# Making the allowed mask of each graph on VectorE instead of GpSimd, with the orders of all engines redone

### Which function is being tuned?

```python
allowed = (adj > 0) | (jnp.swapaxes(adj, 1, 2) > 0) | eye
scores = jnp.einsum('bhqd,bhkd->bhqk', q * scale, k)
scores = jnp.where(allowed[:, None], scores, -jnp.inf)
attn = jax.nn.softmax(scores, axis=-1)
ctx = jnp.einsum('bhqk,bhkd->bhqd', attn, v)
...
x = _layernorm(x + layer0(x, adj)); x = _layernorm(x + layer1(x, adj))
x = _layernorm(x + layer2(x, adj)); x = _layernorm(x + layer3(x, adj))
```

### What does the change do?

The piece `allowed` goes from GpSimd's list to VectorE's (as `next.allowed`), with the same operation, operands and waits. All lists are written anew; below are the parts that concern `allowed`, the first masks and the load of graph 1's input, and the rest are shifts of pieces by a few places.

```diff
 DVE_PROGRAM
-    ... attn.S.19@0 late.rel_mask.0@0 attn.S.20@0 attn.S.21@0 ...
+    ... attn.S.19@0 late.rel_mask.0@0 attn.S.20@0 next.allowed.0@0 attn.S.21@0 ...
-    ... attn.S.31@0 next.barred.0@1 next.barred.1@1 next.barred.2@1 attn.S.0@1 ...
+    ... attn.S.27@0 next.barred.0@1 attn.S.28@0 ... attn.S.31@0 next.barred.1@1 next.barred.2@1 attn.S.0@1 ...
-    ... attn.S.15@1 attn.no_edge.0@0 prep.fold.0@0 attn.S.16@1 attn.S.17@1 ...
+    ... attn.S.15@1 late.rel_mask.1@0 prep.fold.0@0 attn.S.16@1 next.allowed.0@1 attn.S.17@1 ...
 POOL_PROGRAM
-    attn.allowed.0@0 next.adj.0@1 attn.mask.0@0 attn.mask.2@0 attn.mask.4@0 attn.mask.6@0 mid.x.0@0 attn.allowed.0@1
-    attn.mask.0@1 mid.x.0@1 mid.x1.0@0 mid.x1.1@0 attn.mask.2@1 attn.mask.4@1 attn.mask.6@1 mid.y2.0@0 mid.x1.0@1
-    mid.x1.1@1 mid.y2.0@1
+    next.adj.0@1 attn.mask.0@0 attn.mask.2@0 attn.mask.4@0 attn.mask.6@0 attn.mask.0@1 mid.x.0@0 mid.x1.0@0
+    attn.mask.2@1 mid.x1.1@0 attn.mask.4@1 mid.x.0@1 attn.mask.6@1 mid.x1.0@1 mid.x1.1@1 mid.y2.0@0 mid.y2.0@1
 PE_PROGRAM
-    attn.S.0@0 attn.S.1@0 attn.S.2@0 next.proj.2@0 attn.S.3@0 attn.S.4@0 next.proj.0@1 attn.S.5@0 attn.S.6@0
-    attn.S.7@0 next.spread.0@1 next.proj.1@1 attn.S.8@0 attn.M.0@0 attn.S.9@0 ...
+    attn.S.0@0 attn.S.1@0 attn.S.2@0 attn.S.3@0 next.proj.2@0 attn.S.4@0 attn.S.5@0 attn.S.6@0 attn.S.7@0
+    next.proj.0@1 attn.S.8@0 next.proj.1@1 attn.S.9@0 next.spread.0@1 attn.M.0@0 ...
-    ... attn.T.4@1 mid.wo.1@0 attn.V.0@1 attn.T.5@1 ...
+    ... attn.T.4@1 mid.wo.1@0 attn.T.5@1 attn.V.0@1 ...
 SP_PROGRAM
-    next.xT.0@1 prep.weights.0@0 attn.x.0@0 attn.x.0@1 ...
+    next.xT.0@1 attn.x.0@0 attn.x.0@1 prep.weights.0@0 ...
@@ VectorE, next_graph
+                if what == "allowed":
+                    if g:
+                        dve.wait_ge(masked, len(MASKED[0]) * GROUP)
+                    all_barred(dve, g)
+                    nc.vector.tensor_scalar(allowed[:, :, :], barred[g][:, :, :], NEVER / 2, None,
+                                            ALU.is_ge).then_inc(allowed_ready, 1)
@@ GpSimd, piece
-                if what == "allowed":
-                    if g:
-                        pool.wait_ge(masked, len(MASKED[0]) * GROUP)
-                    all_barred(pool, g)
-                    nc.gpsimd.tensor_scalar(allowed[:, :, :], barred[g][:, :, :], NEVER / 2, None,
-                                            ALU.is_ge).then_inc(allowed_ready, 1)
```

More of the change, by code:

```diff
@@ L81 @@
-    attn.V.2@0 attn.S.2@1 attn.T.10@0 attn.V.3@0 attn.S.3@1 attn.T.11@0 attn.S.4@1 prep.fold.0@0 attn.T.12@0
-    attn.S.5@1 attn.T.13@0 attn.S.6@1 attn.V.4@0 attn.S.7@1 attn.T.14@0 attn.T.15@0 attn.M.0@1 attn.S.8@1 attn.V.5@0
-    attn.S.9@1 attn.V.6@0 attn.T.0@1 attn.S.10@1 attn.V.7@0 attn.T.1@1 attn.S.11@1 mid.turn_ctx.0@0 mid.turn_ctx.1@0
-    attn.T.2@1 attn.T.3@1 mid.turn_back.0@0 attn.S.12@1 mid.turn_back.1@0 mid.wo.0@0 attn.T.4@1 mid.wo.1@0 attn.V.0@1
-    attn.T.5@1 mid.turn_z.0@0 attn.S.13@1 attn.T.6@1 mid.ff1.0@0 mid.turn_z.1@0 attn.S.14@1 attn.T.7@1 mid.ff1.1@0
@@ new lines @@
+    next.proj.0@1 attn.S.8@0 next.proj.1@1 attn.S.9@0 next.spread.0@1 attn.M.0@0 next.spread.1@1 next.spread.2@1
+    attn.T.0@0 attn.S.10@0 next.spread.3@1 next.spread.4@1 attn.T.1@0 next.spread.5@1 attn.S.11@0 attn.T.2@0
+    attn.T.3@0 attn.S.12@0 next.spread.6@1 attn.T.4@0 attn.S.13@0 next.spread.7@1 attn.V.0@0 attn.V.1@0 attn.S.14@0
+    attn.T.5@0 next.proj.2@1 attn.S.15@0 attn.T.6@0 attn.T.7@0 attn.M.1@0 attn.S.0@1 attn.V.2@0 attn.S.1@1 attn.T.8@0
+    prep.fold.0@0 attn.T.9@0 attn.S.2@1 attn.V.3@0 attn.S.3@1 attn.T.10@0 attn.T.11@0 attn.S.4@1 attn.T.12@0
@@ new lines @@
+    attn.S.5@1 attn.T.13@0 attn.S.6@1 attn.V.4@0 attn.S.7@1 attn.T.14@0 attn.T.15@0 attn.M.0@1 attn.S.8@1 attn.V.5@0
+    attn.T.0@1 attn.S.9@1 attn.V.6@0 attn.T.1@1 attn.V.7@0 attn.S.10@1 attn.T.2@1 attn.S.11@1 mid.turn_ctx.0@0
+    mid.turn_ctx.1@0 attn.T.3@1 mid.turn_back.1@0 mid.turn_back.0@0 attn.S.12@1 mid.wo.0@0 attn.T.4@1 mid.wo.1@0
+    attn.T.5@1 attn.V.0@1 mid.turn_z.0@0 attn.S.13@1 attn.T.6@1 mid.ff1.0@0 mid.turn_z.1@0 attn.S.14@1 attn.S.15@1
+    mid.ff1.1@0 mid.ff1.2@0 attn.T.7@1 mid.ff2.0@0 mid.ff1.3@0 attn.M.1@1 mid.ff2.1@0 mid.ff2.2@0 mid.ff2.3@0
@@ new lines @@
+    attn.V.1@1 attn.T.8@1 attn.V.2@1 attn.T.9@1 attn.T.10@1 attn.V.3@1 attn.T.11@1 attn.T.12@1 attn.T.13@1
+    mid.turn_y1.0@0 mid.turn_y1.1@0 attn.T.14@1 mid.gat_right.0@0 mid.gat_right.1@0 attn.T.15@1 attn.V.4@1 attn.V.5@1
+    mid.gat_h.0@0 mid.gat_h.1@0 attn.V.6@1 attn.V.7@1 mid.gat_turn.0@0 mid.gat_turn.1@0 mid.gat_sum.0@0
+    mid.gat_turn.2@0 mid.gat_sum.1@0 mid.gat_turn.3@0 mid.gat_sum.2@0 mid.turn_ctx.0@1 mid.turn_ctx.1@1
+    mid.gat_sum.3@0 mid.turn_back.0@1 mid.turn_back.1@1 mid.wo.0@1 mid.wo.1@1 late.agg.0@0 late.agg.1@0 mid.turn_z.0@1
@@ new lines @@
+    late.aggb.0@0 mid.ff1.0@1 mid.ff1.1@1 mid.turn_z.1@1 late.aggb.1@0 mid.ff2.0@1 mid.ff2.1@1 mid.ff1.2@1
+    late.agg.2@0 mid.ff1.3@1 late.rel.0@0 mid.ff2.2@1 late.aggb.2@0 mid.ff2.3@1 late.rel.1@0 late.agg.3@0
+    late.aggb.3@0 late.rel.2@0 late.rel.3@0 mid.turn_y1.0@1 mid.turn_y1.1@1 mid.gat_right.0@1 mid.gat_right.1@1
+    late.turn_y3.0@0 late.turn_y3.1@0 late.near1.0@0 late.near1b.0@0 late.root.0@0 mid.gat_h.0@1 late.near1.1@0
+    mid.gat_h.1@1 late.near1b.1@0 late.near_w.0@0 mid.gat_turn.0@1 late.near_w.1@0 mid.gat_turn.1@1 mid.gat_sum.0@1
@@ new lines @@
+    late.turn_h1.0@0 mid.gat_turn.2@1 late.near2.0@0 late.near2b.0@0 mid.gat_sum.1@1 late.turn_h1.1@0 mid.gat_turn.3@1
+    late.near2.1@0 late.near2b.1@0 mid.gat_sum.2@1 late.near2.2@0 late.near2b.2@0 mid.gat_sum.3@1 late.root.1@0
+    late.near2b.3@0 late.near2.3@0 late.near2.4@0 late.near2.5@0 late.near2b.4@0 late.near2b.5@0 late.agg.0@1
+    late.agg.1@1 late.near_w.2@0 late.near_w.3@0 late.agg.2@1 late.aggb.0@1 late.aggb.1@1 late.rel.0@1 late.rel.1@1
+    late.aggb.2@1 late.agg.3@1 late.aggb.3@1 late.rel.2@1 late.rel.3@1 late.turn_y3.0@1 late.turn_y3.1@1
@@ L106 @@
+    late.near1b.0@1 late.near1.0@1 late.near1.1@1 late.root.0@1 late.near1b.1@1 late.near_w.0@1 late.near_w.1@1
+    late.turn_h1.0@1 late.near2.0@1 late.turn_h1.1@1 late.near2b.0@1 late.near2.1@1 late.near2b.1@1 late.near2.2@1
+    late.near2b.2@1 late.near2.3@1 late.near2b.3@1 late.near2.4@1 late.near2.5@1 late.root.1@1 late.near2b.4@1
+    late.near2b.5@1 late.near_w.2@1 late.near_w.3@1
 """)
 ACT_PROGRAM = order("""
-    next.proj.2@0 next.proj.0@1 next.proj.1@1 attn.M.0@0 next.spread.0@1 next.spread.1@1 attn.T.0@0 next.spread.2@1
@@ L109 @@
[L109 to L113, removed]
@@ L114 @@
-    attn.T.3@1 attn.T.4@1 attn.T.5@1 mid.back.0@0 attn.T.6@1 mid.back.1@0 attn.T.7@1 attn.T.8@1 mid.rstd.0@0
[L115 to L132, removed]
+    next.proj.2@0 next.proj.0@1 next.proj.1@1 next.spread.0@1 attn.M.0@0 next.spread.1@1 next.spread.2@1 attn.T.0@0
@@ new lines @@
+    next.spread.3@1 attn.T.1@0 attn.T.2@0 attn.T.3@0 next.spread.4@1 attn.T.4@0 attn.T.5@0 attn.T.6@0 next.spread.5@1
+    attn.T.7@0 attn.T.8@0 next.spread.6@1 attn.T.9@0 next.spread.7@1 attn.T.10@0 attn.T.11@0 attn.T.12@0 attn.T.13@0
+    attn.T.14@0 attn.M.1@0 attn.T.15@0 attn.T.16@0 prep.fold.0@0 attn.T.17@0 attn.T.18@0 attn.T.19@0 attn.T.20@0
+    attn.T.21@0 attn.C.0@0 attn.T.22@0 attn.T.23@0 attn.T.24@0 attn.T.25@0 attn.T.26@0 attn.T.27@0 attn.T.28@0
+    attn.T.29@0 attn.T.30@0 attn.M.0@1 attn.T.31@0 attn.T.0@1 attn.T.1@1 attn.T.2@1 next.proj.2@1 attn.C.1@0
@@ new lines @@
+    attn.T.3@1 attn.T.4@1 attn.T.5@1 mid.back.0@0 attn.T.6@1 mid.back.1@0 attn.T.7@1 attn.T.8@1 mid.rstd.0@0
+    attn.T.9@1 attn.T.10@1 attn.T.11@1 mid.z.0@0 mid.rstd.1@0 attn.T.12@1 attn.T.13@1 mid.ff1.0@0 mid.z.1@0
+    mid.ff1.1@0 mid.ff1.2@0 attn.T.14@1 mid.ff1.3@0 attn.T.15@1 attn.M.1@1 mid.rstd.2@0 mid.rstd.3@0 attn.T.16@1
+    attn.T.17@1 attn.T.18@1 attn.T.19@1 attn.T.20@1 mid.rstd.4@0 attn.T.21@1 mid.rstd.5@0 attn.T.22@1 attn.T.23@1
+    attn.T.24@1 mid.y1.0@0 attn.C.0@1 mid.y1.1@0 attn.T.25@1 attn.T.26@1 mid.el.0@0 attn.T.27@1 attn.T.28@1 mid.el.1@0
@@ new lines @@
+    attn.T.29@1 mid.score.0@0 mid.score.1@0 mid.score.2@0 attn.T.30@1 mid.score.3@0 attn.T.31@1 mid.h.0@0
+    mid.gat_exp.0@0 mid.gat_exp.1@0 mid.h.1@0 mid.gat_turn.0@0 mid.gat_exp.2@0 mid.gat_turn.1@0 mid.gat_exp.3@0
+    mid.gat_turn.2@0 attn.C.1@1 mid.gat_turn.3@0 mid.rstd.6@0 mid.back.0@1 mid.back.1@1 mid.high.0@0 mid.rstd.7@0
+    mid.rstd.0@1 mid.high.1@0 mid.z.0@1 mid.rstd.1@1 mid.ff1.0@1 mid.ff1.1@1 mid.z.1@1 late.agg.0@0 late.degree.0@0
+    late.agg.1@0 mid.ff1.2@1 mid.rstd.2@1 mid.ff1.3@1 late.degree.0@1 mid.rstd.3@1 late.agg.2@0 late.agg.3@0
@@ new lines @@
+    mid.rstd.4@1 mid.rstd.5@1 mid.y1.0@1 mid.y1.1@1 late.rstd.0@0 mid.el.0@1 mid.el.1@1 late.rstd.1@0 late.high.0@0
+    mid.score.0@1 late.high.1@0 late.y3.0@0 mid.score.1@1 mid.score.2@1 mid.score.3@1 mid.h.0@1 late.near.0@0
+    mid.gat_exp.0@1 mid.gat_exp.1@1 mid.h.1@1 late.near.1@0 mid.gat_turn.0@1 late.elu.0@0 mid.gat_exp.2@1
```

(43 more changed lines are left out.)

28 lines of the change are left out of this document (27 added, 1 removed).

### What did one profiled run look like?

The page is one execution under the profiler, slowest core; times in us unless marked ns, Lnnn a source line. Parts: engine busy times, 40 slices in busy tenths (PEclk is TensorE's granted clock), DMA queues, the critical chain, the costliest instruction groups (busy, mean ns, idle before and its releaser), DMA issues.

```text
span 203.1 us, 3127 instructions; the slowest of 8 cores (197.3 to 203.1 us)
## 1 busy us (share of the span) xinstructions
PE 177.3 (87%) x1020; PEld 107.0 (53%) x1028; DVE 142.1 (70%) x443; ACT 116.0 (57%) x273; POOL 70.0 (34%) x75
## 2 busy tenths in 40 slices
PE   7975899999999999499989899799969899996760
PEld 2332435456425345157724458477847797675550
DVE  4479962354998786835595677887888577575864
ACT  2371136443757646366658895589656984445631
POOL 4820474404481789969446100170000002000000
PEclk9999555555999999889999999999996999999997
DMA  5475828200000000000000000000000000000001
GB/s 134 65 115 143 269 105 153 56 0 0 0 5 0 2 2 0 3 0 0 0 3 0 2 0 5 0 0 0 3 0 2 0 3 0 0 27 28 0 0 53
DMA packets 2464, 5.99 MB, mean 29 GB/s; under 512 B 400, under 2 KB 912, under 8 KB 2192
## 3 DMA queue, kind: packets, MB, share of 16 engines
...
## 4 chain that ended last, share of the span: by engine, by line
PE 68%; DVE 10%; DMA 7%; POOL 5%; issue 5%; ACT 4%; DVEq 0%; POOLq 0%; ACTq 0%
PE C_bank L669 7%; PE A_pair L608 4%; PE ring L621 3%; PE ring L789 3%; PE ring L644 3%; DMA codes<-adj 3%; PE A_pair L711 3%; POOL allowed L1362 3%; PE A_pair L720 3%; DMA wts<-weights 2%; POOL probs L1368 2%; PE B_bank L621 2%; PE B_bank L644 2%; PE ring L648 2%; PE C_bank L797 2%
## 5 line engine op out<-in xcount | busy, mean ns | idle before, releaser
L1368 POOL TENSOR_TENSOR probs<-probs,allowed 128x512 f32<-128x512 f32 x32 | 36.3, 1161 | 29.6 <-ACT probs L910 29.5
L1107 DVE CUSTOM_DVE_ANT_0 ring<-ring,barred 128x512 f32<-128x512 f32 x39 | 27.0, 713 | 12.0 <-PE ring L621 11.5
L910 ACT ACTIVATE probs<-ring 128x512 f32<-128x512 f32 x39 | 22.2, 594 | 12.7 <-PE ring L648 5.2
L1107 DVE CUSTOM_DVE_ANT_0 B_bank<-B_bank,barred 128x512 f32<-128x512 f32 x25 | 17.3, 717 | 9.8 <-PE ring L621 5.6
L910 ACT ACTIVATE probs<-B_bank 128x512 f32<-128x512 f32 x25 | 14.3, 595 | 12.4 <-PE B_bank L648 6.8
L1393 POOL TENSOR_TENSOR skip<-state,rows 128x512 f32<-128x512 f32 x2 | 2.5, 1268 | 53.2 <-DVE state L1134 53.2
L669 PE MATMUL C_bank<-probs,values 128*32 128x512 f32 x128 | 17.7, 632 | 2.9 <-POOL probs L1368 2.9
L1134 DVE TENSOR_SCALAR state<-state,moments,rstd 128x128 f32<-128x128 f32 x40 | 15.0, 419 | 3.3 <-ACT rstd L1013 3.1
L621 PE MATMUL ring<-k_pack,q_pack 64*128 64x512 f32 x39 | 15.0, 579 | 2.1 <-DVE maxima L1107 1.4
L1362 POOL TENSOR_SCALAR allowed<-barred 128x2048 bf16<-128x2048 bf16 x2 | 10.7, 5362 | 11.5 <-DVE barred L1072 11.4
L644 PE MATMUL ring<-q_pack,k_pack 64*128 64x512 f32 x39 | 13.6, 523 | 0.6 <-ACT probs L910 0.6
...
## 6 DMA issues: line engine op xcount, KB each, us to landing
...
```

Source lines behind the costliest of these rows:

```text
L910: nc.scalar.activation(probs[slot % 4][:, j, :], bank_of(g, "T", n), ACT.Exp, scale=SCALE).then_inc(exped, 1)
L1107: nc.vector.tensor_tensor_reduce(out=bank, in0=bank, in1=barred[g][:, t, :], scale=1.0, scalar=-3e38, op0=ALU.add, op1=ALU.max, accum_out= ...
L1368: nc.gpsimd.tensor_tensor(probs[n % 4][:, j, :], probs[n % 4][:, j, :], allowed[:, n % TILES, :], ALU.mult).then_inc(masked, 1)
```

### How long did it take before?

| | |
|---|---|
| median of 3 runs | 207.04 us (205.32 to 209.23) |
| the profiled execution | 204.92 us, of which the span of its slowest core (core 6) is 203.1 us |
| spans of the 8 cores | 197.3 to 203.1 us, mean granted TensorE clock 0.894 to 0.935 |

### What was predicted before the run?

TensorE was taken to bound the kernel, at 87% of the span. The hole's 4.5 us came off, with the other orders neutral: 207.0 - 4.5 = 202.5 us, between 198.5 and 206.5 us.

### What happened to the run time?

The kernel now needs 1.8% more time.

The changed kernel takes 211.65 us, median of 20 runs (208.23 to 212.62), against 206.44 us for the kernel before, median of 20 runs as well (204.95 to 209.23). The ratio of the two is 1.018, with a 95% interval of 1.012 to 1.024: slower, beyond the uncertainty. The typical core hardly changed, the slowest ones did.

The account below looks back on a forecast made before the run.

Parts of the forecast that it names:

- the hole in TensorE's work at 80 us: TensorE, 80 to 85 us: moving GpSimd's mask saves 2.88 us idle and 1.7 us clock, together 4.5 us.
- What VectorE pays for the masks: On VectorE: the two moved masks cost twice 0.69 us, mostly off the path.
- The other orders shift pieces by a few places, and I take them as neutral: All engine lists: the remaining shifts of pieces were taken as neutral, adding nothing to the forecast time.
- The way to a slower kernel that I named: First scores: more VectorE work thins TensorE's, half clock costs 4 us, hole moves to another mask; about 211 us, chance 0.08.

### Why was the prediction wrong?

I forecast 202.5 us, with a chance of 50% for a clear gain and 8% for a loss; the kernel takes 211.65 us and is slower by 1.8% (1.2 to 2.4%).

**What the hole in TensorE's work at 80 us was worth: right in kind, and 0.7 us too large.** The forecast was that the mask on GpSimd, 5.37 us, stood between graph 1's exponentials and its value matmuls, and that taking it away returns 2.9 us of idle time and 1.7 us of clock, 4.5 us in all. With only the two masks moved, the middle stretch, which holds the hole and goes from the first copy of graph 0's context to the last of graph 1's, went from 60.2 us (median) to 56.4 us on all eight cores, 3.8 us less, and 0.0 us of idle time were left ahead of the value matmuls. Somewhat over half of it reached the end: that kernel, with the load of graph 1's adjacency codes made to wait until graph 1's input has landed, takes 203.2 us, a ratio of 0.989 (0.983 to 0.995), or some 2.3 us.

**What VectorE pays for the masks: right.** Twice 0.69 us were forecast, and the two masks took 0.688 us each.

**"The other orders shift pieces by a few places, and I take them as neutral": this is the step that failed.** Their cost had been put at nothing. It failed twice, and the first is the main cause of the outcome.

First, the instruction that I took off GpSimd was also a delay. The 1 MB load of graph 1's adjacency codes stood behind it and went out at 28.4 us; without it the load goes out at 16.3 us. One of the small shifts, the value projection of graph 0 behind the fourth pair of scores instead of ahead of it, also made the 256 KB input of graph 1 be requested later, behind the codes. It then took 7.3 to 10.2 us to land instead of 2.6 to 4.3, and TensorE sat idle for 3.5 to 6.4 us, instead of 0.9 to 2.8, with the clock at half. The early load alone did no harm: in the kernel before with only the masks moved, so that the codes went out early but the input still in front, the ratio was 0.986 (0.970 to 1.002). With the value projection also moved in that kernel, so that the input went out behind the codes, it was 1.016 (1.000 to 1.031). And in the changed kernel, with the codes held until the input had landed and no other difference, the ratio fell from 1.018 (1.012 to 1.024) to 0.985 (0.974 to 0.996); with the value projection put back instead, so that the input went first, it took 205.45 us against 206.95 us before. So the main cause of the slower kernel is that the small load that TensorE waits for goes out behind the large one, and it is worth some 3%. That is the price on the slowest core: the last core to reach the first copy of graph 0's context did so at 64.3 us with the collision and at 57.7 us without, the median core at 57.6 and 56.3 us. In the kernel before with only the masks moved, the same collision cost the median core 8.9 us there, 69.0 against 60.1 us.

Second, the new orders bring graph 0's second normalisation forward, beside GpSimd's additions for graph 1, and four VectorE instructions take 3.76 us on every core, where they took 2.17 us before. TensorE waits there, and the clock falls to half. My reading is that too little attention is left to fill the waits; no run shows that. The middle stretch is 63.5 us long, against 60.2 before and 56.4 with the masks alone, so it gives back all of the hole's 3.8 us and 3.3 more. The lengths are read from the profiles; their cause is open. With GpSimd's two additions run earlier, one 0.7 us VectorE instruction taken out of the normalisation and the codes held back, the four instructions took 1.20 us, and the stretch 57.4 us on four of eight cores but 61.9 to 62.1 us on the others. The kernel's ratio, 0.990 (0.974 to 1.006), is not to be told from the 0.985 (0.974 to 0.996) of the changed kernel with the codes held back alone.

The new orders are not bad everywhere: with the collision gone, the first copy of graph 0's context comes at 56.3 us against 60.6 before, medians over the cores, and the stretch behind graph 1's last copy is 1.6 us shorter. These 5.9 us outweigh the 2.7 us that the middle stretch loses (62.9 against 60.2 us), so the changed kernel without the collision beats the one before.

**The way to a slower kernel that I named: the right time by luck, for the wrong reason.** I said 211 us, through more work on VectorE in the first scores and a longer half clock. VectorE's work was not it, since with the same masks on VectorE and only the codes held back the ratio was 0.985; TensorE waited for a transfer. The half clock did matter in how the loss shows: in the changed kernel's profile six cores were back at full clock at 28 to 33 us and two at 45 and 52 us, with waits of 3.5 to 6.4 us on the six and 6.3 and 3.8 us on the two, and those two are the slowest, at 207.5 and 206.3 us against 196.5 to 201.3 us. Why two stayed low is open.

The kernel before and its profile held the warning. The codes' load stood directly behind the instruction that I removed, and the chain of waits of core 6 went through the landing of the input, 3.42 us from 15.74 us on.
